# A last stage that reads p again and quantises it, in place of stored bytes q

## The diff under test

The second stage quantises and sums as before, but stores no bytes; its four byte buffers become one per tile, and a buffer waits for the sum of the tile before. The bytes of the samples kept on chip stay on chip (`q_first`, and the space of the first p, overlaid as bytes). The last stage takes these four samples first, writes their outputs to their places (`which`), and then loads p of the other 28 in chunks into one buffer (`pc`), quantises each chunk's two halves on VectorE into `q8`, and converts them. The output buffers lie in the space of p kept on chip, HEAD = 3 pairs of samples are unrolled, and memset of gg comes before the wait for the sums.

```diff
--- before.py
+++ after.py
@@ -57,7 +57,6 @@
     out_v = out.rearrange("n (k p) h w -> n p k (h w)", p=P)
     p0_dram = nc.dram_tensor("p0_scratch", [N, K, P, M], F32, kind="Internal").ap()
     p0_v = p0_dram.rearrange("n k p m -> n p k m")
-    q_dram = nc.dram_tensor("q_scratch", [N, P, K, M], U8, kind="Internal").ap()
 
     with ExitStack() as ctx:
         def sb(name, shape, dt=F32, stack=ctx):
@@ -119,6 +118,10 @@
         small = sb("small", [P, 8, K])
         mq, bh, abs_bh, t_d, t_inv, tb_d, abs_bd, row_scale = (small[:, n] for n in range(8))
 
+        lo = sb("lo", [P, K])
+        qa = sb("qa", [P, K])
+        q_first = sb("q_first", [P, K, M], U8)
+
         u_loaded, params_loaded = sem("u_loaded"), sem("params_loaded")
         consts_set = sem("consts_set")
         act_step, vec_step, prepare_step = sem("act_step"), sem("vec_step"), sem("prepare_step")
@@ -128,13 +131,20 @@
         S = M // SUBS
         SC = S // 2
         assert M % (2 * SUBS) == 0 and SC <= BANK
+        PER = NL // RES
+        assert PER * RES == NL
+        p_res = sb("p_res", [P, RES, K, M])
+        q_rest = p_res[:, 0].rearrange("p k m -> p (k m)").bitcast(U8).rearrange("p (r k m) -> p r k m", r=4, k=K)
+
+        def q_kept(i):
+            if isinstance(i, int) and i == 0:
+                return q_first[:]
+            return q_rest[:, bass.ds(i, 1)].rearrange("p r k m -> p (r k) m")
+
         stats = ExitStack()
         xsum = sb("xsum", [P, K, N * SUBS], stack=stats)
         pmax = sb("pmax", [P, K, N * SUBS], stack=stats)
         pmin = sb("pmin", [P, K, N * SUBS], stack=stats)
-        PER = NL // RES
-        assert PER * RES == NL
-        p_res = sb("p_res", [P, RES, K, M], stack=stats)
 
         x_loaded = [sem(f"x_loaded{k}") for k in range(SUBS)]
         p_stored = [sem(f"p_stored{k}") for k in range(SUBS)]
@@ -344,10 +354,8 @@
         PAIRS = NL // 2
 
         p_loaded = [sem(f"p_loaded{t}") for t in range(TILES)]
-        q_stored = [sem(f"q_stored{s}") for s in range(2)]
         mean_done, shift_done = sem("mean_done"), sem("shift_done")
         res_quantised, res_summed = sem("res_quantised"), sem("res_summed")
-        res_stored = [sem(f"res_stored{k}") for k in range(K)]
         quantised, summed = sem("quantised"), sem("summed")
         turned, turned_read = sem("turned"), sem("turned_read")
         scaled_w, scaled_v, abs_done = sem("scaled_w"), sem("scaled_v"), sem("abs_done")
@@ -356,10 +364,7 @@
 
         with ExitStack() as b:
             pt = sb("pt", [P, TILES, M], stack=b)
-            qt = sb("qt", [P, 2, K, M], U8, stack=b)
-            q_res = sb("q_res", [P, K, M], U8, stack=b)
-            qa = sb("qa", [P, K], stack=b)
-            lo = sb("lo", [P, K], stack=b)
+            qt = sb("qt", [P, TILES, M], U8, stack=b)
             hi = sb("hi", [P, K], stack=b)
             same = sb("same", [P, K], stack=b)
 
@@ -387,33 +392,10 @@
                 for t in range(TILES):
                     sp.dma_start(pt[:, t], p0_dram[t // K, t % K]).then_inc(p_loaded[t], 16)
 
-                def pair(n, more=True, resident=None):
-
+                with sp.Fori(0, NL - 2, 2) as n:
                     for t in range(TILES):
-
-                        if t % K == K - 1:
-
-                            sp.wait_ge(summed, K * n + t + 1)
-                        elif more:
-                            sp.wait_ge(quantised, K * n + t + 1)
-                        if more:
-                            sp.dma_start(pt[:, t], p0_dram[n + 2 + t // K, t % K]).then_inc(p_loaded[t], 16)
-                        if t % K == K - 1:
-                            sp.dma_start(q_dram[n + t // K], qt[:, t // K]).then_inc(q_stored[t // K], 16)
-                            if resident is not None and t == K - 1:
-                                i, h = resident
-                                sp.dma_start(q_dram[i + NL, :, h], q_res[:, h]).then_inc(res_stored[h], 16)
-
-                pair(0)
-                with sp.Fori(0, RES) as i:
-                    for h in range(2):
-                        pair(4 * i + 2 * h + 2, resident=(i, h))
-                with sp.Fori(4 * RES + 2, NL - 2, 2) as n:
-                    pair(n)
-                pair(NL - 2, more=False)
-                for s in range(2):
-                    sp.wait_ge(q_stored[s], 16 * PAIRS)
-                    sp.wait_ge(res_stored[s], 16 * RES)
+                        sp.wait_ge(quantised, K * n + t + 1)
+                        sp.dma_start(pt[:, t], p0_dram[n + 2 + t // K, t % K]).then_inc(p_loaded[t], 16)
 
             @block.tensor
             def _(pe):
@@ -478,13 +460,14 @@
                 nc.scalar.activation(wfc_t[:], wfc_ps[:], ACT.Copy)
                 def resident_tile(i, h):
                     act.wait_ge(res_quantised, K * i + h + 1)
-                    nc.scalar.activation(q_res[:, h], q_res[:, h], ACT.Copy,
+                    tile = q_kept(i)[:, h]
+                    nc.scalar.activation(tile, tile, ACT.Copy,
                                          accum_out=qsum[:, h, bass.ds(i + NL, 1)]).then_inc(res_summed, 1)
 
                 def two_samples(p):
                     for t in range(TILES):
                         act.wait_ge(quantised, TILES * p + t + 1)
-                        nc.scalar.activation(qt[:, t // K, t % K], qt[:, t // K, t % K], ACT.Copy,
+                        nc.scalar.activation(qt[:, t], qt[:, t], ACT.Copy,
                                              accum_out=qsum[:, t % K, bass.ds(2 * p + t // K, 1)]
                                              ).then_inc(summed, 1)
 
@@ -543,14 +526,15 @@
                 def two_samples(i):
                     for t in range(TILES):
                         dve.wait_ge(p_loaded[t], 16 * (i + 1))
-                        if t % K == 0:
-                            wait_from(dve, q_stored[t // K], 16 * i)
-                        nc.vector.tensor_scalar(qt[:, t // K, t % K], pt[:, t], lo[:, t % K:t % K + 1],
+                        wait_from(dve, summed, TILES * (i - 1) + t + 1)
+                        nc.vector.tensor_scalar(qt[:, t], pt[:, t], lo[:, t % K:t % K + 1],
                                                 qa[:, t % K:t % K + 1], ALU.subtract, ALU.mult).then_inc(quantised, 1)
 
                 def resident_tile(i, h):
-                    wait_from(dve, res_stored[h], 16 * i)
-                    nc.vector.tensor_scalar(q_res[:, h:h + 1], p_res[:, bass.ds(i, 1), h], lo[:, h:h + 1],
+                    if not isinstance(i, int):
+
+                        dve.wait_ge(res_quantised, K)
+                    nc.vector.tensor_scalar(q_kept(i)[:, h:h + 1], p_res[:, bass.ds(i, 1), h], lo[:, h:h + 1],
                                             qa[:, h:h + 1], ALU.subtract, ALU.mult).then_inc(res_quantised, 1)
 
                 def round_of_pairs(i):
@@ -642,9 +626,11 @@
         widths = [min(P * t, M - at) for t, at in zip(tiles, starts)]
         assert CH % 2 == 1
         LEAD = 2
+        HEAD = RES // 2 + 1
         Y_LAG = 4
         assert LEAD + Y_LAG < CH
-        q_loaded = [sem(f"q_loaded{a}") for a in range(2)]
+        chunk_loaded = [sem(f"chunk_loaded{c}") for c in range(CH)]
+        chunk_quantised = sem("chunk_quantised")
         out_stored = [sem(f"out_stored{a}") for a in range(2)]
         mean_q, constant_done, bias_done = sem("mean_q"), sem("constant_done"), sem("bias_done")
         q_converted, z_done, z_read = sem("q_converted"), sem("z_done"), sem("z_read")
@@ -660,14 +646,15 @@
             def cb(name, shape, dt=F32):
                 return sb(name, shape, dt, stack=c_)
 
-            q8 = cb("q8", [P, 2, K, M], U8)
+            q8 = cb("q8", [P, 2, K, BANK], U8)
             qr = cb("qr", [P, 2, K, M], F16)
             h32 = cb("h32", [P, 2, K, BANK])
             hh = cb("hh", [P, 2, K, BANK], F16)
             hl = cb("hl", [P, 2, K, BANK], F16)
             g32 = cb("g32", [P, G, P])
             gg = cb("gg", [P, 2, G, 2 * P + 2], F16)
-            yo = cb("yo", [P, 2, K, M])
+            yo = p_res[:, 2:4]
+            pc = p_res[:, 1]
             sb_h = cb("sb_h", [P, K])
             hl_sb = cb("hl_sb", [P, P])
             a_sb = cb("a_sb", [P, P])
@@ -693,9 +680,10 @@
 
 
             def phases(eng, phase):
-                phase(0, 0)
-                phase(0, 1)
-                with eng.Fori(1, N // 2 - 1) as i:
+                for r2 in range(HEAD):
+                    phase(r2, 0)
+                    phase(r2, 1)
+                with eng.Fori(HEAD, N // 2 - 1) as i:
                     phase(i, 0)
                     phase(i, 1)
                 phase(N // 2 - 1, 0)
@@ -705,7 +693,7 @@
 
             def exists(r2, a, back=0, ahead=0):
 
-                first, final = (r2, r2) if isinstance(r2, int) else (1, N // 2 - 2)
+                first, final = (r2, r2) if isinstance(r2, int) else (HEAD, N // 2 - 2)
                 n = 2 * first + a - back + ahead
```

(73 more changed lines are left out.)

## The program it belongs to

```python
im = relu(x).transpose(1, 0, 2, 3).reshape(C, -1)
mn = mean(im, axis=1, keepdims=True)
im = im - mn
p = matmul(u.T, im)
p = clip(p, -cv, cv)
dmax, dmin = max(p, axis=1), min(p, axis=1)       # over all samples
scale = 255 / (dmax - dmin)
q = round((p - dmin) * scale) / scale + dmin      # the quantised bytes
p = matmul(u, q)
p = p - mean(p, axis=1, keepdims=True) + mn       # needs the sum of all bytes
# second layer, with p as its x
out = relu(bn(einsum('oc,bchw->bohw', w_conv1, x)))
d = relu(bn(einsum('oc,bchw->bohw', w_dr, out) + b_dr))
xc = d - mean(d, over pixels)
cov = bn(einsum('bim,bjm->bij', xc, xc) / M)
r = einsum('cjh,bch->bcj', w_row, cov) + b_row
att = sigmoid(einsum('oc,bc->bo', w_fc, r) + b_fc)
return x * att[:, :, None, None]
```

## Where the time went without the edit

| | |
|---|---|
| time, median of 3 runs | 1991.42 us (1991.36 to 1998.15) |
| profiled execution | 1991.45 us, span 1989.5 us, mean granted TensorE clock 0.922 |
| busy | PE 1674.8 us (84%), PEld 1316.8 (66%), DVE 1373.0 (69%), ACT 1509.4 (76%), POOL 460.3 (23%) |
| DMA | 438.60 MB, mean 220 GB/s over the span |
| quantising stage | first quantisation starts at 595.1 us, the last ends at 855.96 us |
| last stage | its first z matmul starts at 869.03 us |

### One profiled run, no edit

How to read it: one execution, slowest core, us unless ns; L and a number is a source line. 1 busy time by engine, 2 the same in 40 slices (tenths; PEclk the granted TensorE clock), 3 DMA queues, 4 the chain that set the end, 5 groups by cost and what they waited for, 6 DMA issues and landing times.

```text
span 1989.5 us, 39284 instructions
## 1 busy us (share of the span) xinstructions
PE 1674.8 (84%) x13394; PEld 1316.8 (66%) x13394; DVE 1373.0 (69%) x2409; ACT 1509.4 (76%) x2270; POOL 460.3 (23%) x135
## 2 busy tenths in 40 slices
PE   8999999999942000058999999999999999999998
PEld 8999999999931000035666666666666666666664
DVE  6888888888865443447767676767767676767673
ACT  7777777777755776557888888888888888888886
POOL 7888888888810000000000000000000000000000
PEclk9999999999975555579999999999999999999999
DMA  9999989989968999930323323242423233232414
GB/s 336 373 351 333 371 320 364 374 312 371 376 275 342 386 423 425 426 121 17 144 100 121 121 93 149 81 161 81 161 81 144 98 121 121 93 149 81 162 66 195
DMA packets 95807, 438.60 MB, mean 220 GB/s; under 512 B 8481, under 2 KB 9633, under 8 KB 80673
## 3 DMA queue, kind: packets, MB, share of 16 engines
q1 hardware_dynamic: 95776, 438.21, 57.8%
HBM read 219.82 MB, written 218.37 MB: 220 GB/s over the span
## 4 chain that ended last, share of the span: by engine, by line
PE 53%; ACT 2%; DVE 1%; issue 1%; DMA 0%; ACTq 0%
PE y_ps L829 17%; PE z_ps L855 16%; PE d_ps L805 13%; PE cov_ps L786 5%; ACT h L896 1%; PE ch_ps L840 1%; ACT hh L901 0%; PE ch_ps L818 0%; DVE g L1035 0%; PE ch_ps L817 0%; ACT yo L924 0%; PE cov_ps L789 0%; DMA q<-q_scratch 0%; DVE hl L1026 0%; ACT gg L888 0%
## 5 line engine op out<-in xcount | busy, mean ns | idle before, releaser
L268 POOL TENSOR_TENSOR xl<-xs,xh 128x1568 fp32r<-128x1568 f32 x128 | 459.5, 3590 | 97.0 <-ACT xh L228 97.0
L1026 DVE TENSOR_TENSOR hl<-h,hh 128x1024 f16<-128x1024 f32 (+2 forms) x224 | 244.4, 1091 | 204.9 <-ACT hh L901 204.9
L829 PE MATMUL y_ps<-qr,udh 128*128 128x512 f16 (+2 forms) x896 | 314.5, 354 | 4.1 <-ACT yo L924 3.8
L855 PE MATMUL z_ps<-qr,wh 128*128 128x512 f16 (+2 forms) x896 | 313.6, 353 | 0.6 <-DVE qr L942 0.6
L829 PE MATMUL y_ps<-qr,udl 128*128 128x512 f16 (+2 forms) x896 | 314.0, 354 | 0.0
L855 PE MATMUL z_ps<-qr,wl 128*128 128x512 f16 (+2 forms) x896 | 313.7, 353 | 0.0
L924 ACT ACTIVATE yo<-y_ps,att_cy 128x512 f32<-128x512 f32 (+2 forms) x448 | 298.1, 713 | 11.6 <-PE y_ps L829 6.1
L228 ACT ACTIVATE xh<-xs 128x1568 fp32r<-128x1568 f32 x128 | 194.1, 1517 | 139.9 <-PE pp L285 139.9
L896 ACT ACTIVATE h<-z_ps,sb_h 128x512 f32<-128x512 f32 (+2 forms) x448 | 270.7, 628 | 33.0 <-PE z_ps L855 27.5
L805 PE MATMUL d_ps<-vh,hh 128*128 128x128 f16 (+1 forms) x1600 | 281.9, 219 | 2.1 <-DVE hl L1026 2.1
L805 PE MATMUL d_ps<-vh,hl 128*128 128x128 f16 (+1 forms) x1600 | 281.1, 219 | 0.0
(11 more groups left out here) (158 smaller groups left out, 2744.8 us busy)
## 6 DMA issues: line engine op xcount, KB each, us to landing
xs<-in_x_dram SPq DMA_DIRECT2D x128, 784.0 KB, 6.8
out_dram<-yo SPq DMA_DIRECT2D x31, 3136.0 KB, 9.9
pt<-p_scratch SPq DMA_DIRECT2D x56, 1568.0 KB, 11.0
p_scratch<-po_low SPq DMA_DIRECT2D x56, 784.0 KB, 7.8
p_scratch<-late SPq DMA_DIRECT2D x56, 784.0 KB, 7.8
q<-q_scratch SPq DMA_DIRECT2D x32, 784.0 KB, 10.6
q_scratch<-qt SPq DMA_DIRECT2D x28, 784.0 KB, 11.4
q_scratch<-q_res SPq DMA_DIRECT2D x8, 392.0 KB, 11.9
```

The costliest lines, as they stand in the source:

```text
L268: nc.gpsimd.tensor_tensor(xl[:, k % 2], xs[:, k], xh[:, k % 2].bitcast(F32), ALU.subtract).then_inc(split_done, 1)
L829: last = nc.tensor.matmul(y_ps[:, m, 0:widths[c]], part[:, k, m * P:(m + 1) * P], qr[:, slot, k, columns(c)], start=k == 0 and part is udh ...
L855: last = nc.tensor.matmul(z_ps[:, m, 0:w], part[:, k, m * P:(m + 1) * P], qr[:, a, k, columns(s)], start=k == 0 and part is wh, stop=k == ...
L1026: nc.vector.tensor_tensor(hl[:, par, :, 0:w], h32[:, par, :, 0:w], hh[:, par, :, 0:w], ALU.subtract).then_inc(h_split, 1)
```

## Expected

The prediction took the full DMA queue to pace the quantising stage, with TensorE busy throughout the last stage's 500 us window. Its sum was 1991.4 - 56 - 7 + 8 = 1936 us, range 1920 to 1966.

## Timing with the edit

The kernel now needs 3.1% less time.

The kernel after the change takes 1932.05 us, median of four runs (1931.71 to 1932.48), against 1993.16 us before (1991.36 to 1998.15): ratio 0.969, 95% interval 0.967 to 0.9709, so 61 us faster. The forecast was 1936 us.

What follows compares the result with a forecast made beforehand.

Steps and rivals of the forecast that it cites:

- Bytes out of the full queue: Quantising stage: leaving out 25.7 MB of stores of q frees 61 us of queue at 424 GB/s; 56 us taken as gain.
- the deduction of 5 us: Quantising stage: only 56 of 61 us taken, as loads need 212 us against ScalarE's 180, so DMA sets the pace less clearly.
- The seam: Between last quantisation and next stage: two conversions use on-chip bytes, only a sum and short constants follow; some 7 us saved.
- The last stage: Second quantisation on VectorE, estimated 5 us a sample, 140 us for 28, fits on average into some 320 us idle.
- the charge of 8 us: Last stage: 8 us added for steps that overrun, because VectorE's idle time is uneven over a sample's steps.
- The strongest other side of the prediction: Last stage: VectorE's share of the chain to TensorE lengthens, about half of 5 us a sample shows, 70 us, giving 1998 us.
- The loads of p: Last stage: loads grow by 64 MB, into a queue with 0.29 used; no time was charged for them.

## Afterwards

### Why the prediction was right, and where its terms were off

The main cause of the 61 us: in the quantising stage the DMA queue was full (share 1.01, 424 GB/s between 700 and 850 us) and set the pace, and the change took 25.7 MB of byte stores out of it together with the waits that they forced on their neighbours. With the stores of 28 samples and their waits put back the kernel took 1986.4 us in place of 1932.1, so 54 of the 61 us were theirs. The stage's last quantisation ended 56.5 us earlier; the last stage, from its first z matmul to the end, took 1120.5 us before and 1119.7 after.

**Bytes out of the full queue: right in size, incomplete in cause.** The prediction divided 25.7 MB by 424 GB/s, 61 us, and took 56 of it. The stage gave 56.5. From its first stored tile to its last quantisation the queue moved 24.6 MB less, 58 us at 424 GB/s, and the time it left unused hardly changed, 19 us before and 20 after. But that balance is the meeting of two terms that the prediction lacked, and so in part luck. Bytes cost less than their transfer time: 28 full stores put back with their waits made late (more byte buffers, stores issued later) cost 40 us, where 22.5 MB at the full rate would be 53, since some 5 MB of them, 12 us, fit into two gaps of the queue without stores, 600 to 660 us (busy for only 0.73) and the last 3.5 us of the stage. Against that stand the waits, a load held back for a sum and a quantisation held back for a store's end, which the prediction had at nothing. With these waits close to the tile they are for, in place of late, the kernel took 14 us more with full stores and 12 us with stores of a sixteenth of the bytes. In the kernel before they show not as a lower rate in the middle of the stage, which was 424 GB/s, but at its edges: 334 GB/s between 600 and 660 us, against 363 with late waits, and 38 GB/s in the last 3 us.

The Trainium skill, page "DMA: Bandwidth & Descriptors", section "Rules for kernel authors", advises to issue a DMA early, compute, and wait on its semaphore late. The pair of 1986.4 and 1972.3 us, the same bytes with near and with late waits, agrees with the half on late waits; the stores were issued later there, not earlier.

**The reason for the deduction of 5 us: the wrong place.** It was put down to ScalarE coming close to the pace. Between 660 and 780 us ScalarE still waited 13 us for tiles and the queue was at 1.01. What was missing was the gap ahead of 660 us: there VectorE stood up to 11.9 us at a time for small products of TensorE, the buffers of p were full, and the queue fell to 302 GB/s, which leaves 17 us unused, against 13 (334 GB/s) in the kernel before.

**The seam: right direction, a third of the size.** The prediction had 7 us saved, on the ground that only the last sum and short constants follow the last tile. It saved 2.0. The stage began 4.6 us sooner after the last quantisation, without the last store (8.0 us before, 3.3 after), but took 2.7 us longer from there to the first z matmul, 7.8 in place of 5.1: two conversions (1.3 us), a memset (1.8 us) and gaps (0.4 us) now stood ahead of the reduction of the sums, and after it came two products of TensorE with 1.9 us each. In the kernel before these ended at 868.5 us, 0.3 us behind the reload of q and only 0.6 us ahead of z, so with that order leaving the reload out had next to nothing to give. With the reduction moved to the front, and the conversions and the memset under those products, the stretch was 4.5 us and the kernel took 1928.0 us. The constants were not short; they had been in the shadow of the load that the change removed.

**The last stage: right that it fits, the charge of 8 us was not needed.** VectorE's work grew by 78 us in 500 (353 to 432), or 5.4 us a sample of 34.6 us, close to the 5 estimated. TensorE stayed busy for 500 of 500 us. With the quantisation of this stage left out the kernel took 1931.4 us, so the second quantisation costs under 1 us in all. The work went into time in which VectorE had waited: in the middle 500 us its waits for the rounded h fell from 91 to 39 us. The strongest other side of the prediction, half of the work visible and 1998 us, did not come about with this amount of work. The kernel goes there when the quantisation is done twice: 2005.8 us, 2.6 us a sample, with VectorE 95% busy and TensorE waiting for it.

**The loads of p: right.** The DMA share of the last stage rose from 0.29 to 0.55. VectorE, which reads the chunks, waited for none of them, and the stage took 1119.7 us.

What stays open: of the 12 to 14 us of the waits, how much the load behind a sum and how much the quantisation behind a store make; they were only removed together, and with more byte buffers, whose own worth was not measured. The 7 us between the run with the stores of 28 samples and the kernel before hold the stores of the four kept samples (3.2 MB, 7.6 us at 424 GB/s) and the rest of the seam; that was not split either.

### What to carry to other kernels

Where a stage keeps the DMA queue full, bytes stored only to be read again can be dearer than computing them again in a stage where the queue and the computing engine have idle time: here 90 MB of fp32 loads in place of 26 MB of bytes did not lengthen the last stage, and leaving the 26 MB of stores out gave 61 us. Price such a store by its bytes over the queue's rate, then take off what a gap in the queue would have carried and add the waits that it imposes on its buffers, and issue it late, into more buffers, if it has to stay. When a load goes, look at what it hid: move the reduction that everything waits for ahead of work that can lie beneath its consumers.

### What the runs showed of the hardware

- A full queue isn't always a fast one. With stores of 49 KB and near waits in it, a DMA share of 1.00 stood for 390 GB/s (rows of 196 bytes) and 406 GB/s (rows of 6272); the same 6272-byte rows with late waits left it at 425. Full stores with near waits ran at 424 in the kernel before, and at 391 in the 2000.22 us execution of the kernel with the stores put back. The lost time is in the loads: between 700 and 780 us their 12544-byte packets took 475 ns each on average in the changed kernel and 476 in the kernel before, but 505 ns at 390 GB/s, 493 at 406, and 516 in the 2000.22 us execution. Why they take longer there is open.
- The same 49 KB a store in 256 pieces of 196 bytes took 5.9 us more over 28 stores than in 8 partitions of 6272 bytes, 0.2 us each (number of partitions and length of rows changed together). The Trainium skill, page "DMA: Bandwidth & Descriptors", section "Specifications", asks for transfers of at least 512 bytes for the full rate; the direction agrees, and the price here was small.
- VectorE's margin was nearly all usable, but not quite. In the changed kernel it is idle 68 of 500 us, 4.7 us a sample; with another 5.4 us or so a sample the kernel lost 2.6 us a sample, 0.7 for work beyond the idle time and the rest for the 25 of 500 us that stayed idle (1.8 us a sample).
